# A gate on landed gathers and a queue of due chunks, in the gather loop of a four-stage sequence model

### What does this kernel compute?

```python
wave = _silu(x @ wave_w.T + wave_b).reshape(Bb, Ll, 2, H)
...
pos = base[None, :, None] + s_idx[None, None, :] * freq_avg[:, :, None] + phase_avg[:, :, None]
pos = jnp.clip(pos, 0.0, Ll - 1.0)
lo = jnp.floor(pos).astype(jnp.int32)
hi = jnp.minimum(lo + 1, Ll - 1)
frac = pos - lo.astype(x.dtype)
...
g_lo = xh[b_ix, lo]
g_hi = xh[b_ix, hi]
g = g_lo + frac[..., None, None] * (g_hi - g_lo)
out_h = jnp.einsum('blshd,blhs->blhd', g, w)
```

### What was edited?

Each gather semaphore is split: one counts the first two gathers of a chunk, another the third. Before GpSimd issues a chunk it waits until the first two gathers of the chunk before it have landed. A chunk that comes due is put in a list, `due`; the oldest is issued when the list holds more than two, and the whole list is issued behind each wait for a tile's scores or its probabilities times values. VectorE waits for both semaphores.

```diff
-            **{f"c_gather{i}": 16 * SC * -(-(CHUNKS - i) // GB) for i in range(GB)},
+            **{f"c_gather{i}": 16 * (SC - 1) * -(-(CHUNKS - i) // GB) for i in range(GB)},
+            **{f"c_third{i}": 16 * -(-(CHUNKS - i) // GB) for i in range(GB)},
...
+            due = []
+
             def first(b, what, *a):
                 if what in ("S", "O"):
                     wait_filled(pool, (what, *a), b)
+                    while due:
+                        gather(*due.pop(0))
...
+                prev, of = (n - 1, b) if n else (CHUNKS - 1, b - 1)
+                if of >= 0:
+                    wait(pool, f"c_gather{prev % GB}", of, 16 * (SC - 1) * (prev // GB + 1))
                 t, c = divmod(n, NCH)
                 for s in range(SC):
                     pool.indirect_dma_start(
                         gat[:, n % GB, s, :], None, tables[b % 2],
                         bass.IndirectOffsetOnAxis(ap=idx[:, t, SC * c + s:SC * c + s + 1], axis=0),
-                    ).then_inc(SEM[f"c_gather{n % GB}"], 16)
+                    ).then_inc(SEM[f"c_{'third' if s == SC - 1 else 'gather'}{n % GB}"], 16)
...
                     n = a[0] + GB - 1
                     if n < CHUNKS:
-                        gather(b, n)
+                        due.append((b, n))
+                    while len(due) > (2 if n < CHUNKS - 1 else 0):
+                        gather(*due.pop(0))
...
+            def landed(b, n):
+                wait(dve, f"c_gather{n % GB}", b, 16 * (SC - 1) * (n // GB + 1))
+                wait(dve, f"c_third{n % GB}", b, 16 * (n // GB + 1))
+
...
-                    wait(dve, f"c_gather{n % GB}", b, 16 * SC * (n // GB + 1))
+                    landed(b, n)
...
-                wait(dve, f"c_gather{(BCH * (j + 1) - 1) % GB}", b - 1, 16 * SC * ((BCH * (j + 1) - 1) // GB + 1))
+                landed(b - 1, BCH * (j + 1) - 1)
```

### What did one profiled run look like?

The page is one execution under the profiler, slowest core; times in us unless marked ns, Lnnn a source line. Parts: engine busy times, 40 slices in busy tenths (PEclk is TensorE's granted clock), DMA queues, the critical chain, the costliest instruction groups (busy, mean ns, idle before and its releaser), DMA issues.

```text
span 2321.3 us, 31895 instructions
## 1 busy us (share of the span) xinstructions
PE 1712.9 (74%) x12145; PEld 1138.7 (49%) x12153; DVE 1251.8 (54%) x2158; ACT 987.0 (43%) x2363; POOL 1111.9 (48%) x1069
## 2 busy tenths in 40 slices
PE   5687876766777866677787675778678678988866
PEld 3354534445445534355455443455455345666645
DVE  6665644655666545566665535655564553343345
ACT  3465663223544551344454542344354443343333
POOL 0000026475557445565656354754665376767630
PEclk8999997878998977878998887788898888899876
DMA  3010023132223232232323321322323353323211
GB/s 135 10 24 15 19 51 95 57 101 84 80 81 102 67 80 82 80 92 82 90 86 90 71 83 60 93 89 72 90 89 89 62 154 92 90 84 93 85 46 37
DMA packets 93421, 178.73 MB, mean 77 GB/s; under 512 B 21452, under 2 KB 50264, under 8 KB 93016
## 3 DMA queue, kind: packets, MB, share of 16 engines
q0 software_dynamic: 50688, 138.48, 21.1%
q1 hardware_dynamic: 42584, 38.23, 5.7%
HBM read 151.46 MB, written 9.44 MB: 69 GB/s over the span
## 4 chain that ended last, share of the span: by engine, by line
PE 37%; DVE 20%; another core or an unknown queue 16%; ACT 10%; issue 10%; POOL 4%; SPq 1%; DMA 1%; DVEq 0%; POOLq 0%; ACTq 0%
PE c L1613 5%; DVE pool_c L1236 4%; POOL pool_c L730 4%; PE pb L1509 3%; PE pa L1509 2%; PE ta L1543 2%; ACT pool_a L772 2%; DVE ssq L1133 2%; DVE pool_a L1186 2%; PE tb L1390 1%; PE sc L1588 1%; ACT pool_a L837 1%; DVE pool_a L1156 1%; PE ta L1517 1%
## 5 line engine op out<-in xcount | busy, mean ns | idle before, releaser
L730 POOL DMA_INDIRECT pool_c<-rows_of_x,idx x1056 | 1109.1, 1050 | 1116.4 <-DVE pool_c L1324 405.2
L1613 PE MATMUL c<-ident,pool_c 128*128 128x128 f32 x2112 | 339.1, 303 | 71.0 <-DVE pool_c L1236 48.1
L1613 PEld LDWEIGHTS c<-ident,pool_c 128*128 128x128 f32 x2112 | 279.4, 158 | 153.4 <-issue 92.3
L1236 DVE TENSOR_TENSOR pool_c<-pool_c 128x768 f32<-128x768 f32 x352 | 331.2, 951 | 21.0 <-DMA pool_c<-rows_of_x,idx 20.7
L861 ACT ACTIVATE prob<-sc,nmax 128x128 f32<-128x128 f32 x512 | 179.3, 374 | 0.1
L772 ACT COPY pool_a<-tb 128x512 f32<-128x512 f32 x188 | 112.4, 598 | 109.5 <-remote 53.3
L1156 DVE TENSOR_TENSOR pool_a<-ta,rinv 128x512 f32<-128x512 f32 x64 | 44.2, 691 | 174.8 <-remote 134.9
L1543 PE MATMUL ta<-vmix,pool_a 128*64 128x64 f32 x1024 | 77.6, 233 | 79.1 <-ACT pool_a L772 78.6
L1517 PE MATMUL ta<-ident,pool_a 128*128 128x128 f32 x512 | 84.9, 316 | 68.9 <-DVE pool_a L1156 44.5
L1143 DVE TENSOR_REDUCE nmax<-sc 128x8 f32<-128x1024 f32 x64 | 77.5, 1211 | 105.4 <-remote 97.7
L1509 PE MATMUL pb<-wqkv,pool_a 128*128 128x512 f32 x192 | 116.8, 691 | 17.4 <-DVE xm L1161 8.8
(11 more groups left out here) (413 smaller groups left out, 3347.8 us busy)
## 6 DMA issues: line engine op xcount, KB each, us to landing
pool_c<-rows_of_x,idx POOLq DMA_INDIRECT x1056
vmix<-vring SPq DMA_DIRECT2D x128, 128.0 KB
rows_of_x<-x2tok SPq DMA_DIRECT2D x16, 256.0 KB
xtok<-in_x SPq DMA_DIRECT2D x4, 512.0 KB
x_of_all<-x2tok SPq DMA_DIRECT2D x8, 256.0 KB
out<-pool_c SPq DMA_DIRECT2D x8, 256.0 KB, 2.3
wqkv<-in_wqkv SPq DMA_DIRECT2D x1, 1536.0 KB
xtok<-x_of_all SPq DMA_DIRECT2D x3, 512.0 KB
```

The source lines that it names most:

```text
L730: pool.indirect_dma_start(gat[:, n % GB, s, :], None, tables[b % 2], bass.IndirectOffsetOnAxis(ap=idx[:, t, SC * c + s:SC * c + s + 1], ax ...
L1236: V.tensor_tensor(g4, g4, wv, ALU.mult).then_inc(SEM["c_prod"], 1)
L1613: ins = mm(out[:, c:c + P], x, ident[:], start=(i == 0 and k == 0), stop=(i == BCH - 1 and k == len(parts) - 1), is_transpose=True, skip_g ...
```

### How long did it take before?

| | us |
|---|---|
| time, median of 3 runs (2311.58 to 2330.1) | 2312.14 |
| the profiled execution's own time | 2323.12 |
| its span | 2321.3 |
| TensorE busy | 1712.9 (74%) |
| VectorE busy | 1251.8 (54%) |
| ScalarE busy | 987.0 (43%) |
| GpSimd busy | 1111.9 (48%) |
| gathers, all 1056 | 1109.1, 1050 ns each in the mean |
| VectorE multiplying chunks, 352 | 331.2, 951 ns each |

### What did the forecast say?

The prediction took the last batch as bound by the gathers GpSimd issues, with no work removed and a wait added ahead of each chunk. 2312 + 28 us gave 2340 us, range 2255 to 2390 us.

### Faster or slower?

The edit saved 1.7% of the run time.

The change made the kernel faster by 1.7%: 2285.37 us median of 10 runs (2273.25 to 2293.28), against 2324.38 us of the kernel before (10 runs, 2311.58 to 2332.28) beside it; ratio 0.9829, 95% interval 0.9798 to 0.986.

What follows compares the result with a forecast made beforehand.

Steps and rivals of the forecast that it cites:

- A loop of about 5.05 us instead of 3.75 us: Last batch: waiting 3.8 us from a chunk's second gather start to its landing adds 1.3 us to each chunk's loop.
- the 3.75 us of its floor: Last batch: gathers issue one every 1.25 us, so a chunk of three costs at least 3.75 us.
- 0.48 us on each of 65.7 chunks, 32 us: Last batch: loss of the 5.05 us loop against the trace's 4.57 us a chunk; 28 us of it taken.
- The hoped-for sooner landing: Last batch: a shorter line of gathers should land somewhat sooner, so 28 us of the 32 us loss was taken.
- The queue of two delays gathers only [...] I give that nothing: Where GpSimd waits for scores or outputs: five chunks fetched ahead, so no effect; in the tail it changes nothing.
- the rival: Unknown queue, 16% of chain, some 370 us: spacing gathers returns a fifth, less 28 us, about 2266 us; over 1% faster 0.30.

### Why was the forecast wrong?

The main cause of the measured gain: in the kernel before, GpSimd issues gathers in runs of about seven, 0.3 us apart, and during such runs the others often see late what TensorE has finished. In the three batches with attention 375 of 1050 of TensorE's signals came 1 to 15 us after its modelled end (296 of them for sure), and none of 231 before the first gather. The gate breaks the runs after every third gather. That the break is what counts is shown by a pause of about 0.8 us ahead of each chunk, which waits for no data: it made these batches 74 us shorter, against 70 us by the whole change beside it. The three batches became 87 us shorter (1497.7 to 1410.9 us between the starts of gathers), the last batch 50 us longer (397.7 to 447.4 us), and 39 us were left in the time, 2324.38 to 2285.37 us.

The prediction: 2340 us, slower; measured 2285.37 us, faster. Point by point:

- "A loop of about 5.05 us instead of 3.75 us" for a chunk in the last batch: the number came out (447.4 us for 88 chunks are 5.08 us), but by luck. The prediction took 3.8 us from the start of a gather's issue to its landing, from 2025.57 to 2029.34 in the chain before. The gather that landed last there was the next one, the third of its chunk:

```profile
2025.57 0.95 POOL L730 DMA_INDIRECT pool_c<-rows_of_x,idx  x1 [0.30 <-issue]
2026.82 0.95 POOL L730 DMA_INDIRECT pool_c<-rows_of_x,idx  x1 [0.30 <-issue]
2029.56 0.96 DVE L1236 TENSOR_TENSOR pool_c<-pool_c 128x768 f32<-128x768 f32 x1 [1.44 <-DMA pool_c<-rows_of_x,idx]
```

The chain's wait of 2.52 us begins with its issue at 2026.82. With 2.52 us the prediction's own working gives 1.25 + 2.52 = 3.77 us a chunk, hardly more than the 3.75 us of its floor, and so no loss. In the kernel after, the second gather of a chunk of the last batch landed 2.8 us after its issue began, in the median, and GpSimd began the next chunk 0.74 us after that, a step that the prediction did not have. The two together came near its 3.8 us.
- "0.48 us on each of 65.7 chunks, 32 us", cut to 28 us: too small. The 65.7 chunks are those of two windows; the last batch has 88, went from 397.7 to 447.4 us and so lost 50 us, 0.56 us a chunk. The hoped-for sooner landing gave nothing back in the total. With the gate left out of the last batch alone the kernel took 2249.49 us, against 2292.44 us of the whole change beside it.
- "The queue of two delays gathers only [...] I give that nothing": right for the queue. With the queue alone the ratio was 0.9995 (0.9955 to 1.0034).
- The step that failed and turned the sign: the sum has no term for the three earlier batches, since VectorE hardly waits for gathers there. They became 87 us shorter. The gate was judged by who waits for its data. What counted was who waits while GpSimd issues. The row for it was at hand, 16% of the chain with an unknown sender, and it went into the rival alone.
- The rival, that the 16% is "other transfers held up behind bursts of gathers": right about the bursts, wrong about what is held up. Its fifth of 370 us, 74 us, came near the 87 us that the batches lost, but by luck, since it was taken without a row for it; being faster by over 1% was given 0.30. The waits on the unknown sender, all 237 of them, were for signals that TensorE alone sends, and with a sixteenth of the data in each gather the kernel took as long (ratio 1.0008) with 374 late results. With a break of about 0.8 us on GpSimd ahead of each chunk, which waits for no data, it was faster by 2.2% (ratio 0.9781, 0.9719 to 0.9843), and the batches fell by 74 us, against 70 us by the whole change on that chip.

The profile's page says that TensorE's ends are modelled. The Trainium skill, page "Perfetto Trace Analysis", section "Summary: the profiler window per engine type", has it more sharply: for TensorE the reported end is an estimate, and the propagation of its signal is not in the window. This trace agrees: the scores' records end at 1014.94 and VectorE, waiting for nothing else, starts at 1021.67. The Trainium skill, page "SBUF — State Buffer", section "SBUF: two separate sides", says that a DMA and a compute operation cannot slow each other there; for the gathers' data the run with a sixteenth of them agrees (ratio 1.0008).

What stays open: whether TensorE itself stands still during a run of issues or only its signals are held, since its records can't tell; what the queue adds to the gate, since the two kernels were not run side by side; and why the kernel before took 2285.36 us in one group of runs and 2324 to 2329 us in the others. In that group the gate alone was 1.0% slower than the kernel before (1.0103, 1.0051 to 1.0154), with the gated kernel's own stages as elsewhere (1418.0 us and 447.5 us). So the gain is measured twice, as 1.7% and 1.5% (0.9829 and 0.9854), but need not hold on every chip; in that group the gated batches were only 42 us shorter than with the queue alone (1418.0 and 1460.3 us), less than the last batch loses. How much of the gain is the clock's (mean 0.85 to 0.89 in the batches) was not separated either.

### What carries over to other kernels?

Where the chain of waits names an unknown sender, look at which tiles and signals its waiters depend on: if one engine makes them all, that engine's results come late, and the question is what the others were doing meanwhile. In this kernel a run of indirect gathers issued back to back cost TensorE's consumers more than the gathers' data did; where other work depends on TensorE, try breaking such a run up by a wait or a short pause, and measure it beside the old kernel on the same chip. Leave the gate out of a stage that is paced by the gathers' issue itself: the whole change brought 70 to 87 us beside the attention, and its gate cost 38 us beside the experts.

### What did the runs show of the hardware that was not expected?

- TensorE's results were seen 1 to 15 us late in 375 of 1050 cases in the three batches, where gathers are issued, and in none of 268 outside (231 before the first, 37 after the last). In the stretch shown, gaps of 0.3 us between issues did not let the scores through, and VectorE went on 0.67 us after the last issue ended; over the three batches, 114 of the 296 sure cases came through while a run went on.
- The lateness goes with the issue of a gather, not with its size: 374 of 1050 with 64 bytes a row, 375 with 1 KB. An issue took 1054 ns in the mean with the one and 1050 ns with the other.
- Breaking the runs at every third gather does not end it: 216 of 1050 were still late with the whole change (142 for sure), 300 with the short pause (201 for sure), but only 2% and 7% of the chain hung on them.
- No late signal of VectorE or ScalarE shows up among the waits on the unknown sender: all 237 of them (859 us) are for TensorE's signals.
